# Routing's exponentials ahead in each light step, and five experts' second weights read from a bf16 copy in DRAM

### Which function is being tuned?

```python
def _coor_descent(s, k):            # the routing, for q and for kv
    for _ in range(20):
        sb = (s + b) / cur
        a = cur * (logk - logsumexp(sb))
        b = -relu(s + a)
        cur = max(cur * 0.7, 0.03)
    return exp((s + a + b) / cur)   # then top_k, 1024 of 2048 tokens

# light: windows of 64 tokens, each looks at itself and both neighbours, 8 heads of 64
light = softmax(bq @ bk.T) @ bv @ light_out_w
# heavy: full attention among the 1024 routed queries and 1024 routed keys
x = x + light + out.at[idx_q].set(heavy)
# experts: 8, top 2 of them for each token, hidden width 2048
h1, h3 = xn @ W1[e].T + ..., xn @ W3[e].T + ...
y_e = (silu(h1) * h3) @ W2[e].T + ...
x = x + sum_e gates[:, e] * y_e
```

### What was edited?

A step of the light loop now begins with one routing step (`r_a`, the exponentials), then gives TensorE the scores, then the next routing step (`r_b`, matmul and logarithm), then VectorE the row maximum, then VectorE the last part of the routing iteration (`r_c`), and then ScalarE the light exponentials. Before, both routing steps came after scores, maximum, exponentials and turns. Besides, once the last rows of `x` have landed, five transfers cast the second weights of experts 1 to 5 into the DRAM buffer `w2d`; `load_w2` reads these experts from there. Experts 0, 6 and 7 stay as they were.

```diff
+    w2d = nc.dram_tensor("w2d", [8, 128, 16, 1024], BF16, kind="Internal").ap()
...
     def r_b(cur):
         a = T7(lambda E: E.matmul(RPS[:, 256:258], ones_f[:, :], psm[:, :], start=True,
                                   stop=True), rt["e"])
-        a = R7("scalar", lambda E: E.activation(lnS[:, :], RPS[:, 256:258], AF.Ln), a)
+        rt["ln"] = R7("scalar", lambda E: E.activation(lnS[:, :], RPS[:, 256:258], AF.Ln), a)
+
+    def r_c(cur):
         rt["na"] = V(lambda E: E.scalar_tensor_tensor(na[:, :], lnS[:, :], cur, mk[:, :],
-                                                      ALU.mult, ALU.add), a)
+                                                      ALU.mult, ALU.add), rt["ln"])
...
-        steps += [lambda c=cur: r_a(c), lambda c=cur: r_b(c)]
+        steps += [(lambda c=cur: r_a(c), None), (lambda c=cur: r_b(c), lambda c=cur: r_c(c))]
...
+    late = []
+
+    def rest():
+
+        while late:
+            late.pop()()
 
     def feed(n=1):
         for _ in range(n):
             if done[0] < len(steps):
-                steps[done[0]]()
+                rest()
+                now, then = steps[done[0]]
+                now()
+                if then:
+                    late.append(then)
                 done[0] += 1
...
+    PRE = range(1, 6)
+    for e in PRE:
+        w2t = P.dma("gpsimd", "w2d", lambda E, e=e: E.dma_start(w2d[e], dr["w2h"][e]), xld[15])
     while todo:
         some(1)
         feed(1)
+        rest()
...
     for k in range(32 + 4):
+        feed(1)
         if k < 32:
             l_scores(k)
+        feed(1)
+        if k < 32:
+            l_max(k)
+        rest()
+        if k < 32:
+            l_exp(k)
         if 0 <= k - 2 < 32:
             l_turn(k - 2)
-        feed(1)
         if k >= 5 and k % 2 == 1:
             l_out((k - 5) // 2)
         if 0 <= k - 3 < 32:
             l_av(k - 3)
-        feed(1)
     feed(99)
+    rest()
...
-        E.dma_start(dst, dr["w2h"][e, :, lo_:hi_, :]).then_inc(sW2, 16)
+        if e in PRE:
+            E.wait_ge(*w2t)
+        src = w2d if e in PRE else dr["w2h"]
+        E.dma_start(dst, src[e, :, lo_:hi_, :]).then_inc(sW2, 16)
```

More of the change, by code:

```diff
@@ L482, in r_b @@
                                   stop=True), rt["e"])
-        a = R7("scalar", lambda E: E.activation(lnS[:, :], RPS[:, 256:258], AF.Ln), a)
+        rt["ln"] = R7("scalar", lambda E: E.activation(lnS[:, :], RPS[:, 256:258], AF.Ln), a)
+    def r_c(cur):
         rt["na"] = V(lambda E: E.scalar_tensor_tensor(na[:, :], lnS[:, :], cur, mk[:, :],
-                                                      ALU.mult, ALU.add), a)
+                                                      ALU.mult, ALU.add), rt["ln"])
     cur = 4.0
-    steps += [r_max]
+    steps += [(r_max, None)]
     for it in range(19):
         cur = max(cur * 0.7, 0.03)
-        steps += [lambda c=cur: r_a(c), lambda c=cur: r_b(c)]
+        steps += [(lambda c=cur: r_a(c), None), (lambda c=cur: r_b(c), lambda c=cur: r_c(c))]
     def count(src, tok):
@@ L595, in r_pos @@
                                                ALU.add), b)
-    steps += [r_key, r_thr, r_need, r_pos]
+    steps += [(r, None) for r in (r_key, r_thr, r_need, r_pos)]
     done = [0]
+    late = []
+    def rest():
+        while late:
+            late.pop()()
     def feed(n=1):
@@ L677, in l_scores, with l_max @@
         L["s"][k] = T(f, L["e"].get(k - 2), *(allq + [kz, more] if k < 2 else []))
+    def l_max(k):
+        sp = S2[k % 2]
         nm = lsm[k % 4]
@@ L681, in l_scores, with l_exp @@
             negate=True), L["s"][k], L["o"].get(k - 4))
+    def l_exp(k):
+        sp = S2[k % 2]
+        nm = lsm[k % 4]
         for h in range(4):
```

### What does the profiler show before the change?

The page is one execution under the profiler, slowest core; times in us unless marked ns, Lnnn a source line. Parts: engine busy times, 40 slices in busy tenths (PEclk is TensorE's granted clock), DMA queues, the critical chain, the costliest instruction groups (busy, mean ns, idle before and its releaser), DMA issues.

```text
span 1903.8 us, 24153 instructions; the slowest of 8 cores (1843.0 to 1903.8 us)
## 1 busy us (share of the span) xinstructions
PE 1448.8 (76%) x8543; PEld 738.4 (39%) x8619; DVE 600.6 (32%) x1364; ACT 493.5 (26%) x993; POOL 302.8 (16%) x334
## 2 busy tenths in 40 slices
PE   0478552278588888450999898689899999999996
PEld 0233231144244445230435453434444443455542
DVE  2841445285667655451111111111111111111110
ACT  0354330154255543230212111111211021121100
POOL 1000520600400003316002112020300130100011
PEclk9999655589656578775999999899999999999998
DMA  9200600602480029968519999999994498670023
GB/s 203 89 0 1 89 1 1 200 20 64 119 140 1 1 83 225 241 180 218 107 33 169 173 172 176 171 173 179 169 175 80 64 180 147 110 126 1 1 45 52
DMA packets 63451, 208.48 MB, mean 110 GB/s; under 512 B 15584, under 2 KB 24040, under 8 KB 51832
## 3 DMA queue, kind: packets, MB, share of 16 engines
q0 software_dynamic: 38272, 159.27, 47.7%
q1 hardware_dynamic: 21440, 44.55, 7.7%
q10 hardware_dynamic: 3536, 2.29, 0.6%
HBM read 266.50 MB, written 51.55 MB: 167 GB/s over the span
## 4 chain that ended last, share of the span: by engine, by line
PE 59%; DVE 10%; DMA 10%; issue 9%; ACT 7%; another core or an unknown queue 2%; POOL 1%; DVEq 0%; ACTq 0%; SPq 0%; POOLq 0%
PE pall L1657 23%; PE pall L1711 14%; PE pall L421 3%; DVE hsm L919 2%; PE pall L1662 2%; DMA w<-w13h 2%; PE pall L791 2%; DMA w2c<-w2h 2%; DMA rowsF<-cs 2%; PE pall L1629 2%; PE pall L913 2%; DMA xst<-xg 1%; PE pall L410 1%; PE pall L1715 1%
## 5 line engine op out<-in xcount | busy, mean ns | idle before, releaser
L1657 PE MATMUL pall<-xTe,w 128*128 128x384 bf16 (+3 forms) x2804 | 518.1, 338 | 4.9 <-DVE gT L1693 2.3
L1657 PEld LDWEIGHTS pall<-xTe,w 128*128 128x128 bf16 x2816 | 262.5, 98 | 224.0 <-issue 33.9
L1693 DVE TENSOR_TENSOR gT<-silu,pall 128x384 bf16<-128x384 f32 (+3 forms) x176 | 101.8, 579 | 483.4 <-ACT silu L1682 483.4
L1682 ACT ACTIVATE silu<-pall 128x384 f32<-128x384 f32 (+3 forms) x176 | 89.9, 511 | 456.4 <-PE pall L1662 456.3
L1867 POOL DMA_INDIRECT out<-yst,meta x37 | 59.0, 1593 | 658.3 <-DVE yst L1747 639.7
L1711 PE MATMUL pall<-w2a,gT 128*128 128x512 bf16 (+1 forms) x493 | 121.7, 386 | 29.3 <-DMA w2c<-w2h 25.7
L1711 PE MATMUL pall<-w2b,gT 128*128 128x512 bf16 (+1 forms) x592 | 140.4, 380 | 0.0
L1747 DVE TENSOR_SCALAR yst<-pall,meta 128x512 f32<-128x512 f32 (+1 forms) x37 | 27.8, 750 | 289.7 <-PE pall L1715 289.7
L683 ACT ACTIVATE lp<-pall,lsm 128x256 bf16<-128x256 f32 x128 | 59.1, 474 | 140.2 <-DVE lsm L679 88.0
L1733 ACT ACTIVATE yst<-pall,meta 128x512 f32<-128x512 f32 (+1 forms) x37 | 25.5, 689 | 257.9 <-PE pall L1715 257.8
L923 ACT ACTIVATE lp<-pall,hsm 128x1024 bf16<-128x1024 f32 x64 | 71.5, 1117 | 76.0 <-DVE hsm L921 54.3
(11 more groups left out here) (284 smaller groups left out, 1762.8 us busy)
## 6 DMA issues: line engine op xcount, KB each, us to landing
w<-w13h POOLq DMA_DIRECT2D x64, 1024.0 KB, 32.4
w2b<-w2h POOLq DMA_DIRECT2D x16, 1024.0 KB
w2a<-w2h POOLq DMA_DIRECT2D x8, 1792.0 KB
xr<-x SPq DMA_DIRECT2D x16, 512.0 KB, 4.3
xtk<-x SPq DMA_DIRECT2D x16, 512.0 KB, 8.1
out<-xtk SPq DMA_DIRECT2D x16, 512.0 KB, 9.5
hrow<-hst SPq DMA_DIRECT2D x8, 512.0 KB, 2.7
wqkv<-wqkv POOLq DMA_DIRECT2D x3, 1024.0 KB, 24.8
```

Source lines behind the costliest of these rows:

```text
L1657: E.matmul(HB[k + j][:, 0:w], w13[hc // 2][:, hc % 2, j, d, :], xTe[:, d, o:o + w], start=(d == 0), stop=False)
L1682: E.activation(silu[i % 2][:, 0:w], HB[2 * (i % 2)][:, 0:w], AF.Silu).then_inc(aS, 1 if i < 16 * nk - 1 else NUP + 1 - 16 * nk)
L1693: E.tensor_tensor(gT[:, i // nk, o:o + w], silu[i % 2][:, 0:w], HB[2 * (i % 2) + 1][:, 0:w], ALU.mult).then_inc(dG, 1 if i < 16 * nk - 1 e ...
```

### How fast was the old version?

| | us |
|---|---|
| median of 3 runs | 1902.95 (1900.06 to 1912.74) |
| the profiled execution | 1905.33, span 1903.8 |
| spans of the cores | 1843.0 to 1903.8 |
| PE busy | 1448.8 (76%) |
| DVE busy | 600.6 (32%) |
| ACT busy | 493.5 (26%) |
| transfers issued by GpSimd (q0), share of 16 engines | 47.7% |

### What did the forecast say?

The prediction took the light loop as bound by a routing-and-light chain, then by TensorE's order, and the experts' early stretch by DMA casts: 1903 - 28 (routing) - 16 (experts) + 7 (instruction fetching) = 1866 us, range 1844 to 1888.

### What happened to the run time?

New time over old: 0.9653, so faster.

The changed kernel took 1840.74 us (median of 4 runs, 1837.07 to 1871.68) against 1904.93 us; the ratio is 0.9653 with a 95% interval of 0.9608 to 0.9697. The slowest core of the profile is now core 2. Some executions of a kernel take some per cent longer, mostly with a lower granted clock on one die; here that is the one of 1871.68 us.

What follows compares the result with a forecast made beforehand.

Steps and rivals of the forecast that it cites:

- A routing iteration falls from 6.8 to 4.6 us: Light attention loop: with routing beside scores and maximum, TensorE's order binds, 4.6 us instead of 6.8 per iteration.
- All later stages move forward by 28 us: After the light loop: about 13 of 19 routing iterations get shorter, saving about 28 us for every later stage.
- The experts give back 16 us, 8 us for each of two copies: Experts' bound stretch: second weights uncast take 16 us instead of 24, so two experts return some 16 us.
- Later experts are bound by TensorE and gain nothing: Experts after the two in the bound stretch: TensorE limits them, so uncast second weights save 0 us.
- Casting 21 MB takes 122 us and is over at 215 us: Early stages from 90 us: cast at 173 GB/s, about 122 us, over near 215, delaying heavy weights some 15 us.
- Fetching instructions through loaded DMA engines costs 7 us: While the added cast loads the DMA engines: slower instruction fetching may add 7 us.
- The case in which the slow cast starves the engines and the time ends at 1912 us: DRAM-to-DRAM cast at half rate: starves instructions, delays heavy weights and scatters over 45 us; about 1912 us.

### Why the prediction came out too high

The main cause of the measured outcome: the time fell by 64 us, of which about 34 us come from the new order, by shorter iterations of the routing, and about 26 us from the second weights that arrive uncast, by the end of TensorE's waits for them. The light attention has a standstill of one die's cores (below). In two profiles in which the same cores stand still, that of before and the second of the whole change, core 6 shows both parts: the experts begin at 911.0 and 877.0 us (34 us earlier), and their stage takes 992.8 and 966.4 us (26 us less). The other 4 us of the 64 are what the first profile of the change and the second differ by. With one part alone the same core shows nearly the same amounts: with the new order alone its experts began 31 us earlier, and with the copies alone their stage was 28 us shorter. I had forecast 28 and 16 us, and a cost of 7 us that hardly appeared. Direction and both mechanisms were right, three sizes were off, all to the same side.

**A routing iteration falls from 6.8 to 4.6 us: right.** I took the 4.6 us from TensorE's groups in order; three iterations in the trace after take 13.70 us, 4.57 each. The last 13 of the 19, those in the light attention, give 28 us.

**All later stages move forward by 28 us: mis-sized by some 5 us.** From the first light exponential to the first scatter, core 6 took 134.5 us before and 100.8 us with the new order alone, 34 us less. From the first light exponential to the last exponentials of the routing it was 82.9 and 53.7 us, 29 us less; from there to the positions of the rows, which the scatters wait for, it was 50.5 and 46.0 us. These last steps of the routing, a term that the sum did not have, are the other 5 us (4.5). The first matmul of the heavy attention came 30 us earlier there.

**The experts give back 16 us, 8 us for each of two copies: the step that failed, and the largest error.** Both factors were too small: the rate that made it 8 us, and the number of waits that two experts stand for. The 16 us came from 205 GB/s at a DMA share of 0.79, scaled to 260 GB/s. But those transfers, between 780 and 880 us, were a mixture of gathers, stores and some cast weights, and a busy share does not turn such a mixture into the rate of another transfer; between 720 and 800 us a like mixture brought 247 GB/s at a share of 0.98. Where the copies of core 6 are read, the trace shows more (window of 10 us, with clock, DMA share and GB/s last):

```profile
990.00:1000.00 10.00, 10.00 (x74) 6.23 (x73) 1.95 (x4) 1.75 (x4) 0.53 (x1) 1.00 0.97 312
```

The reads of the next three experts' copies brought 305 to 331 GB/s in windows of 5 us. At 312 GB/s 4.2 MB take an estimated 13.4 us, and not 16; cast, they take an estimated 24 us at 173 GB/s. So a copy saves some 11 us of transfer. What that can give back was to be read off before: TensorE's waits for transfers in that stretch. In the trace of before, from 1000 to 1360 us:

```profile
PE pall L1711 <- DMA w2c<-w2h: 25.7, 4, 16.0
PE pall L1657 <- DMA w<-w13h: 1.5, 1, 1.5
```

That is 27 us in all, and the copies took all of it; the stage became 26 to 28 us shorter. The waits grow from expert to expert; those at the second weights of experts 1, 2 and 3 (in brackets the wait):

```profile
1061.28 1.46 PE L1711 MATMUL pall<-w2a,gT 128*128 128x512 bf16 x6 [1.15 <-DMA w2c<-w2h]
...
1150.19 2.76 PE L1711 MATMUL pall<-w2a,gT 128*128 128x512 bf16 x6 [6.87 <-DMA w2c<-w2h]
...
1241.31 2.77 PE L1711 MATMUL pall<-w2a,gT 128*128 128x512 bf16 x6 [15.97 <-DMA w2c<-w2h]
```

I had read the last of them alone, as 15.4 us in the chain, and let it confirm the 16. The other cores had 20 to 31 us of such waits. Cores 2 to 7 gained what they had waited to within 9 us, and cores 0 and 1 some 11 to 19 us more (40 and 41 us), which I have not traced; the time follows cores 2 and 6, which have the longest experts' stages and gained 23 to 27 us.

**Later experts are bound by TensorE and gain nothing: nearly right.** With the copies of experts 1 and 2 only, TensorE of core 6 still waited 5.8 us once, at expert 3, where before it waited 16.0, and the stage was 20 us shorter than before and not 26. So the first two copies shorten the wait of the third expert too, all weights being asked for on one queue. Three copies have work to do. Before, expert 4 waited only 1.7 us and expert 5 not at all; what the last two copies give was not tried alone.

**Casting 21 MB takes 122 us and is over at 215 us: wrong.** The five casts land like this on core 6 (the first, the median and the last of them, in us from its issue at about 95 us):

```profile
DMA to landing us min/median/max: 42.7/117.1/191.5
```

They end near 286 us, since DRAM to DRAM moved 110 GB/s and the cast into SBUF 173 GB/s, from which I had priced it. The heavy weights wait behind them and the scatters behind the heavy weights: 336.8 us instead of 304.6 us with the new order alone. That undid the earlier release of the scatters, but not the gain of the slowest core. On cores that do not stand still it costs: core 0 began the heavy attention at 365.2 us with the new order alone, and in the second profile of the whole change at 384.5 us, after a wait of 24 us for the scattered rows. On core 6, which stood in both, it was 399.7 and 393.7 us. The slowest core of that profile, core 6, is of the second sort.

**Fetching instructions through loaded DMA engines costs 7 us: not seen.** No row stood behind the 7 us. In the projections, with the DMA share at 0.99 instead of 0, core 6's TensorE worked 82.8 of 105 us, where it had worked 81.3, and the light attention began 2 us later than before. With the copies alone core 6's experts did begin 7.6 us later, but over the eight cores the heavy attention began from 9 us earlier to 6 us later there, and under the new order written copies cost nothing: with the scatters at nearly the same time, core 6's experts began at 875.4 us with them and at 876.7 us without. The case in which the slow cast starves the engines and the time ends at 1912 us did not come, though its first condition nearly did, with 110 GB/s for 173.

**What I had not in the sum at all: a standstill of about 30 us in the light attention.** While the scatters of the routed rows run, TensorE of the four cores of one die pauses; over four cores in each of eight profiles, the longest piece of such a pause was 28 to 32 us in eleven of the 32 cases, and 13 to 46 us over all. Such a pause of 31 us stands in the trace before, on core 6; no step of my prediction mentions it, and the change left it in place. It depends on the scatters: with these held until the light attention had ended, no core paused, and that attention ended at 355 to 359 us on six cores instead of 392 to 405 us on the four that stand. The kernel then took 1859.1 us, since the heavy attention waits for the scatters too: on core 6 it began at 409.4 us, 16 us later than with the standstill.

**Why the parts alone do not add up.** The new order alone gave 21 us, the copies alone 20, both together 64. I took the missing 23 us for an effect of the standstill, which lay on cores 0 to 3 in the first profile of the whole change and on cores 4 to 7 in that of before. That theory fell: a second profile of the whole change had it on cores 4 to 7, and the kernel took 1844.6 us, 4 us more. Stage by stage core 6 comes nearer. With the new order alone it ended at 1868 us, 35 us earlier, but the kernel's median was 1884 us: in the profile core 5 was the slowest, with 1889 us, and in another execution core 2, with 1878 us. Core 5 had lost 10 us in the sum and the gate, where I can't say why. That is 16 of the 23 us. With the copies alone core 6 gained 28 us in the experts and began them 7.6 us late, whose cause is open too. That is the rest.

Corrected with what core 6 measured in the second profile of the whole change, the sum is 1904 - 34 - 26 = 1844 us. It restates that core's time (1843.4 us) and is no test. With what core 6 gained from each part alone, 35.4 and 20.5 us, it is 1848 us.

**One rate behind all three transfers.** A cast into SBUF that brings 173 GB/s reads 346 GB/s from DRAM, as f32. The copy from DRAM to DRAM reads 220 and writes 110 GB/s, together 330. The uncast reads came to 312 GB/s at a share of 0.97. Counted as bytes at DRAM, the three agree within 11%. That one limit lies behind them is argued from this and was not tested. The Trainium skill, in "DMA: Bandwidth & Descriptors", section Specifications, gives about 358 GB/s as a core's share of the DRAM; the three rates lie 3 to 13% below it. If bytes read and written both count against that figure, which the page does not say, four MB in bf16 would take an estimated 12 us and the five casts an estimated 176 us; the rate above gives 13.4 us, and the casts took 191 us.

### What carries over to other kernels?

Price a transfer by the bytes at its DRAM end, read and written together: here that put a cast, an uncast read and a copy within 11% of one rate. What faster transfers can return is first of all the sum of the busy engine's waits for them, which stands in the trace before (27 us on core 6, which gained 26 to 28); add all of them up, since one wait in the chain is not the whole. Ask what is queued behind a long background transfer, and take stages of the same core when parts of a change are added up, since the slowest core may be another one in each run.

### What did the runs show of the hardware?

- With the 32 indirect transfers of the scatters running (232 GB/s at a DMA share of 0.70), TensorE and VectorE of the four cores of one die paused (on core 6 before, 31 us and 18 us in one piece), and those of the other die did not. TensorE's longest piece was 28 to 32 us in eleven of 32 cases; the shortest such piece was 13 us, the longest 46 us, and one core had two of 15 us. In eight of the nine profiles the scatters overlap the light attention; cores 4 to 7 paused in seven of them and cores 0 to 3 in one, the first of the whole change. With the scatters moved out, none paused. That these cores waited for their code is only argued; why one die alone pauses stays open.
- Background transfers at a DMA share of 0.99 for 190 us cost the projections hardly anything: core 6's light attention began at 202.2 to 205.9 us in six profiles with them, and at 203.3 to 204.1 us in the three without.
- A cast from DRAM to DRAM moved 110 GB/s of bf16, against 173 GB/s into SBUF and 312 GB/s for the same weights uncast.
- Loads issued behind the five long casts on the same queue landed late: the first heavy weights took 93 us from issue to landing, and 10 us before.
